# A segment softmax in a graph layer: penalties from node counts, one scan each way, one exchange of borders, exponential from PSUM

**Profile.** The page is one execution under the profiler, slowest core; times in us unless marked ns, Lnnn a source line. Parts: engine busy times, 40 slices in busy tenths (PEclk is TensorE's granted clock), DMA queues, the critical chain, the costliest instruction groups (busy, mean ns, idle before and its releaser), DMA issues. The chain is left out here.

```text
span 2150.2 us, 37434 instructions
## 1 busy us (share of the span) xinstructions
PE 1453.8 (68%) x6640; PEld 829.1 (39%) x6652; DVE 1465.3 (68%) x4166; ACT 603.6 (28%) x1336; POOL 1070.4 (50%) x1066
## 2 busy tenths in 40 slices
PE   1772676666666738886106888814887878887896
PEld 0331343333333426664104555512343433443453
DVE  4886655454544429998898989996556555655387
ACT  1651444444444400000104665500000000000243
POOL 3002677777777730000004888824777777777000
PEclk9995788888888955555657999966878887877898
DMA  5522888888887549994004777724333333334201
GB/s 116 141 74 76 271 310 301 292 290 300 287 300 270 201 145 341 335 329 147 0 0 150 213 212 213 223 65 138 105 105 104 105 104 105 105 105 99 31 25 36
DMA packets 248937, 363.81 MB, mean 169 GB/s; under 512 B 62423, under 2 KB 192240, under 8 KB 248804
## 3 DMA queue, kind: packets, MB, share of 16 engines
q0 software_dynamic: 53248, 156.99, 21.6%
q1 hardware_dynamic: 145330, 128.38, 19.8%
q10 hardware_dynamic: 50226, 76.90, 12.0%
HBM read 243.85 MB, written 124.89 MB: 171 GB/s over the span
## 5 line engine op out<-in xcount | busy, mean ns | idle before, releaser
L1187 POOL DMA_INDIRECT rows<-exchange_row,exchange_idx x416 | 424.4, 1020 | 160.8 <-issue 115.6
L1873 POOL DMA_INDIRECT neighbours_nbr<-h_rows,src_of x416 | 394.8, 949 | 179.0 <-issue 68.8
L1683 POOL TENSOR_TENSOR attend_msg<-attend_val,scores_or_h 128x512 f32<-128x512 f32 x208 | 213.4, 1058 | 416.7 <-DMA attend_val<-rows 392.0
L1910 PE MATMUL neighbours_nb_ps<-neighbours_nbr,neighbours_oh 128*128 128x272 f32 x832 | 297.5, 475 | 92.1 <-DMA neighbours_nbr<-h_rows,src_of 34.0
L1172 PE MATMUL exchange_psV<-tab,exchange_hot 128*128 x1248 | 317.0, 377 | 0.0
L1096 ACT ACTIVATE exchange_row<-exchange_psV 128x512 f32<-128x512 f32 x416 | 222.7, 604 | 301.4 <-DMA rows<-exchange_row,exchange_idx 198.8
L1962 DVE TENSOR_TENSOR acc<-acc,neighbours_nb_ps 128x272 f32 x416 | 179.0, 430 | 176.3 <-PE neighbours_nb_ps L1910 175.9
L1729 PE MATMUL attend_att_ps<-attend_msg,attend_oh 128*128 128x272 f32 x832 | 219.9, 414 | 47.6 <-DVE acc L1762 28.6
L1910 PEld LDWEIGHTS neighbours_nb_ps<-neighbours_nbr,neighbours_oh 128*128 128x128 f32 x832 | 152.9, 211 | 219.2 <-DVE neighbours_nbr L1948 166.2
L1410 PE MATMUL scores_psQ<-tab,scores_hot 128*128 x1248 | 179.5, 283 | 64.5 <-DVE scores_hot L1420 35.9
L1169 PE MATMUL exchange_psV<-parts,exchange_A6T 111*128 111x256 bf16 x416 | 130.0, 313 | 107.9 <-ACT exchange_row L1096 106.5
(11 more groups left out here) (330 smaller groups left out, 1979.4 us busy)
## 6 DMA issues: line engine op xcount, KB each, us to landing
attend_val<-rows SPq DMA_DIRECT2D x416, 128.0 KB, 2.4
scores_kq<-rows ACTq DMA_DIRECT2D x208, 128.0 KB
scores_kq<-rows SPq DMA_DIRECT2D x208, 128.0 KB, 3.9
scores_hot<-slotT SPq DMA_DIRECT2D x26, 512.0 KB
scores_or_h<-loT ACTq DMA_DIRECT2D x22, 512.0 KB
scores_or_h<-keyT ACTq DMA_DIRECT2D x22, 512.0 KB, 5.1
exchange_hot<-loD ACTq DMA_DIRECT2D x22, 512.0 KB, 6.2
exchange_rec_in<-planes SPq DMA_DIRECT2D x416, 2.0 KB
```

What stands on the lines that cost most here:

```text
L1187: pool.indirect_dma_start(out=s.rows, out_offset=bass.IndirectOffsetOnAxis(ap=idx[:, j // G % 4, j % G:j % G + 1], axis=0), in_=row[:, j % ...
L1683: pool.tensor_tensor(msg[:, half, q:q + 2, 0:DIM].rearrange("p g (h d) -> p g h d", h=H), val[:, group, q:q + 2, :].rearrange("p g (h d) - ...
L1873: pool.indirect_dma_start(out=nbr[j % TWO][:, 0:DIM], out_offset=None, in_=s.h_dram, in_offset=bass.IndirectOffsetOnAxis(ap=s.src_of[:, j: ...
L1910: pe.matmul(ps[q % 4][:, 0:LW], oh[:, half, q, :], nbr[half * G + q][:, :], start=True, stop=True).then_inc(summed, 1)
```

**Starting point.**

| what | before |
|---|---|
| median of 3 runs | 2149.96 us |
| profiled execution, its own time | 2152.02 us |
| its span | 2150.2 us |
| granted TensorE clock, mean of the span | 0.788 |
| TensorE busy | 1453.8 us (68%) |
| VectorE busy | 1465.3 us (68%) |
| ScalarE busy | 603.6 us (28%) |
| GpSimd busy | 1070.4 us (50%) |

**Computes.**

```python
N, E, H, D = 3125, 50000, 16, 8
qe = q[s] * SCALE + (edge_attr @ Wq_rpe + bq_rpe).reshape(e, H, D)
ke = k[t] + (edge_attr @ Wk_rpe + bk_rpe).reshape(e, H, D)
compat = einsum('ehd,ehd->eh', qe, ke)
m  = segment_max(compat, s, num_segments=n)
ex = exp(compat - m[s])
attn = ex / (segment_sum(ex, s, num_segments=n)[s] + EPS)
out  = segment_sum((v[t] * attn[..., None]).reshape(e, DIM), s, num_segments=n)
x = layernorm(x + out)     # then a second layer: neighbours' sum, GRU cell, layernorm
```

**Patch.** The kernel after works out the penalties at the end of the exchange, from running counts of nodes: two distances to the first and last node of a block, and one that is zero only where a node begins. While the scores are made, ScalarE widens each set to 16 heads and scales it by -1e30, TensorE turns it (39 turns of four matmuls, two of the eight PSUM banks), and ScalarE copies it out as bf16 over a used part of the table. Scores are written in the order of the turn. In the softmax stage one scan goes forward, in 13 pieces, and one backward; borders go out once for both directions; the carried values are put in by two elementwise passes; and ScalarE takes the exponential while it reads the turned differences from PSUM.

```diff
                 def slot_nodes():
                     dve.wait_ge(sums, 2)
-                    link(dve.tensor_tensor_scan(nodes, s.ones[:, 0:1].to_broadcast([P, J]), psR[1][:, 0:J], 0.0, ALU.mult, ALU.add))
-                    link(dve.tensor_tensor(nodes, nodes, psR[1][:, 0:J], ALU.subtract))
-                    link(dve.tensor_tensor(nodes, nodes, psR[0][:, 0:J], ALU.add))
+                    by_block = lambda a: a.rearrange("p (b g) -> p b g", g=NG)
+                    whole = lambda a: a.to_broadcast([P, G, NG])
+                    link(dve.tensor_tensor_scan(numbers, s.ones[:, 0:1].to_broadcast([P, J]), psR[1][:, 0:J], 0.0, ALU.mult, ALU.add))
+                    link(dve.tensor_tensor(first_of, numbers, psR[1][:, 0:J], ALU.subtract))
+                    link(dve.tensor_tensor(nodes, first_of, psR[0][:, 0:J], ALU.add))
+                    dve.tensor_tensor(by_block(s.marks[:, 0, :]), by_block(nodes), whole(by_block(first_of)[:, :, 0:1]),
+                                      ALU.subtract).then_inc(marked, 1)
+                    dve.tensor_tensor(by_block(s.marks[:, 1, :]), whole(by_block(numbers)[:, :, NG - 1:NG]), by_block(nodes),
+                                      ALU.subtract).then_inc(marked, 1)
+                    dve.scalar_tensor_tensor(out=s.marks[:, 2, :], in0=firsts, scalar=1.0, in1=s.okS[:, :], op0=ALU.add,
+                                             op1=ALU.subtract).then_inc(marked, 1)
+                    dve.wait_ge(marked, 2)
                     link(dve.tensor_tensor(nodes, nodes, s.base[0][:, :], ALU.subtract))
                     link(dve.tensor_tensor(nodes, nodes, s.okS[:, :], ALU.mult))
                     dve.tensor_scalar(s.relS[:, 0:J], nodes, -1.0, None, ALU.add).then_inc(rel_made, 1)
...
-        psQ = [pb(f"psQ{a}", [P, QUAD, DH], F32) for a in range(8)]
+        BANKS = 6
+        psQ = [pb(f"psQ{a}", [P, QUAD, DH], F32) for a in range(BANKS)]
+        psM = [pb(f"psM{a}", [P, QUAD, P], F32) for a in range(2)]
+        MARKS = 3 * (NG // QUAD)
+        rows_of = (s.first_seg, s.last_seg, s.pen[:, 0:NG * P].rearrange("p (g e) -> p g e", e=P))
+        marks_v = [s.marks[:, k, :].rearrange("p (b g) -> p g b", g=NG) for k in range(3)]
+        mark_rows = sb("mark_rows", [P, 2, QUAD, P], BF16)
+        mark_spread = sem("mark_spread")
+        mark_turned, mark_kept, pen_end = sem("mark_turned"), sem("mark_kept"), sem("pen_end")
...
+                def spread_marks(m):
+                    act.activation(mark_rows[:, m % 2, :, :].rearrange("p a (b h) -> p a b h", h=H),
+                                   marks_v[m % 3][:, m // 3 * QUAD:(m // 3 + 1) * QUAD, :, None].to_broadcast([P, QUAD, G, H]),
+                                   ACT.Copy, scale=-BIG).then_inc(mark_spread, 1)
+                spread_marks(0)
+                spread_marks(1)
                 for g in range(1, J // G, 2):
                     load_group(act, first, g)
+                    for m in range(max(g - 3, 0), min(g - 1, MARKS)):
+                        act.wait_ge(mark_turned, m + 1)
+                        k, at = m % 3, m // 3 * QUAD
+                        act.activation(rows_of[k][:, at:at + QUAD, :], psM[m % 2][:, :, :], ACT.Copy).then_inc(mark_kept, 1)
+                        if m + 2 < MARKS:
+                            spread_marks(m + 2)
             @block.tensor
             def _(pe):
                 tile = [pe.alloc_register(f"score_tile{q}") for q in range(G)]
+                def turn_marks(m):
+                    pe.wait_ge(mark_spread, m + 1)
+                    if m >= 2:
+                        pe.wait_ge(mark_kept, m - 1)
+                    for a in range(QUAD):
+                        last = pe.matmul(psM[m % 2][:, a, :], mark_rows[:, m % 2, a, :], s.ident_b[:, :], start=True, stop=True,
+                                         skip_group_check=True)
+                    last.then_inc(mark_turned, 1)
                 for j in range(J):
                     r, b = j // QUAD, j // SPAN
                     if j % G == 0:
                         pe.load(tile, s.tile_of[0][0:1, j:j + G])
                     if j % SPAN == 0:
                         pe.wait_ge(hot_made, b + 1)
-                    if j % QUAD == 0 and r >= 8:
-                        pe.wait_ge(added, r - 7)
+                    if j % 8 == 4 and j // 8 < MARKS:
+                        turn_marks(j // 8)
+                    if j % QUAD == 0 and r >= BANKS:
+                        pe.wait_ge(added, r - BANKS + 1)
                     t = pe.snap(tile[j % G], min_val=0, max_val=NT - 1)
                     for a in range(3):
-                        last = pe.matmul(psQ[r % 8][:, j % QUAD, :], hot[:, b % 3, j % SPAN * P:(j % SPAN + 1) * P],
+                        last = pe.matmul(psQ[r % BANKS][:, j % QUAD, :], hot[:, b % 3, j % SPAN * P:(j % SPAN + 1) * P],
                                          s.tab[:, bass.ds(t, 1), a, DIM + DH:], start=(a == 0), stop=(a == 2),
                                          skip_group_check=True)
...
                 def total(g):
                     dve.wait_ge(multiplied, 2 * g + 2)
-                    dve.tensor_reduce(s.score[:, g * G:(g + 1) * G, :],
-                                      prod[:, g % 2, :, :].rearrange("p g (h d) -> p g h d", d=D), AX_X, ALU.add).then_inc(summed, 1)
+                    split = [q for q in range(G + 1) if q in (0, G) or (g * G + q) % NG == 0]
+                    for q, end in zip(split, split[1:]):
+                        b, at = (g * G + q) // NG, (g * G + q) % NG
+                        last = dve.tensor_reduce(s.score_rows[:, at:at + end - q, b, :],
+                                                 prod[:, g % 2, q:end, :].rearrange("p g (h d) -> p g h d", d=D), AX_X, ALU.add)
+                    last.then_inc(summed, 1)
+                dve.memset(s.pen[:, NG * P:], -BIG).then_inc(pen_end, 1)
...
-                link(dve.tensor_scalar(less[:, :], s.relS[:, 0:J], 0.0, None, ALU.is_ge))
-                link(dve.scalar_tensor_tensor(out=s.validS[:, :], in0=s.relS[:, 0:J], scalar=P - 1.0, in1=less[:, :],
-                                              op0=ALU.is_le, op1=ALU.mult))
-                link(dve.tensor_tensor(s.src_key[:, :], s.relS[:, 0:J], s.base[0][:, :], ALU.add))
-                link(dve.tensor_scalar(less[:, :], s.validS[:, :], 1.0, BIG, ALU.subtract, ALU.mult))
-                for b in range(G):
-                    dve.tensor_tensor(by_row[:, :, b, :], score_v[:, b, :, :],
-                                      less_v[:, b, :, None].to_broadcast([P, NG, H]), ALU.add).then_inc(masked, 1)
...
-                    dve.tensor_copy(quad_row[:, r % 2, :].rearrange("p (g b h) -> p g b h", g=QUAD, h=H),
-                                    key_v[:, :, r * QUAD:(r + 1) * QUAD].rearrange("p b g -> p g b")[:, :, :, None]
-                                    .to_broadcast([P, QUAD, G, H])).then_inc(key_rows, 1)
-                dve.wait_ge(key_evicted, NG // QUAD)
...
-                link(dve.tensor_tensor(pen[:, 0:L], key[:, 1:L + 1], key[:, 0:L], ALU.not_equal))
-                link(dve.tensor_scalar(pen[:, 0:L], pen[:, 0:L], -BIG, None, ALU.mult))
-                link(dve.tensor_reduce(edge[:, 1:2], pen[:, 0:L], AX_X, ALU.min))
...
-                link(dve.tensor_tensor_scan(mx[:, :], pen[:, 0:L], sc[:, :], -BIG, ALU.add, ALU.max))
...
-                link(dve.tensor_tensor_scan(mx[:, :], pen[:, 0:L], sc[:, :], carried[:, 0:1], ALU.add, ALU.max))
...
-                link(dve.tensor_reduce(edge[:, 1:2], pen[:, 1:L + 1], AX_X, ALU.min))
-                link(dve.tensor_tensor_scan(key[:, 0:L][:, ::-1], pen[:, 1:L + 1][:, ::-1], mx[:, :][:, ::-1],
-                                            -BIG, ALU.add, ALU.max))
...
-                link(dve.tensor_tensor_scan(key[:, 0:L][:, ::-1], pen[:, 1:L + 1][:, ::-1], mx[:, :][:, ::-1],
-                                            carried[:, 1:2], ALU.add, ALU.max))
-                hand(dve.tensor_tensor(sc[:, :], sc[:, :], key[:, 0:L], ALU.subtract))
...
+                for r in range(R):
+                    dve.wait_ge(kept, r + 1)
+                    if r:
+                        dve.wait_ge(largest, r)
+                    dve.tensor_tensor_scan(mx[:, cols(r)], s.pen[:, cols(r)], sc[:, cols(r)],
+                                           -BIG if r == 0 else mx[:, r * QUAD * P - 1:r * QUAD * P], ALU.add, ALU.max).then_inc(largest, 1)
+                dve.wait_ge(largest, R)
+                dve.tensor_tensor_scan(mx[:, :][:, ::-1], s.pen[:, 1:L + 1][:, ::-1], mx[:, :][:, ::-1], -BIG, ALU.add,
+                                       ALU.max).then_inc(largest, 1)
...
+                link(dve.tensor_copy(edge[:, 1:2], mx[:, 0:1]))
+                dve.tensor_tensor(wide[:, :, :], blk[:, None, :].to_broadcast([P, 5, G]), edge[:, :, None].to_broadcast([P, 5, G]),
+                                  ALU.mult).then_inc(edges_made, 1)
```

(188 more changed lines are left out.)

20 lines of the change are left out of this document (6 added, 14 removed).

**After the run.** The edit saved 3.1% of the run time.

The kernel after took 2081.26 us (median of 4 runs, 2076.28 to 2089.05) against 2149.56 us: ratio 0.9687, 95% interval 0.9662 to 0.9712, 68 us less. The profiled execution of after is the slowest of its four runs (2089.05 us, span 2087.3 us); its span is 62.9 us shorter than before's.

A forecast was written before the change was run, and what follows sets the result against it. The prediction took the softmax stage's serial VectorE chain to add directly to the end time, and TensorE to pace the scores' stage. Its sum was 2150 - 74 (softmax) + 2 (new operations) + 18 (turns) = 2096 us, range 2070 to 2108.

The forecast's parts named there:

- one serial chain on VectorE: Softmax stage: 137.1 us of scans and passes that nothing else covers; the stage gives back about 74 us.
- The sum of the new stage: Softmax stage after: scores 2, forward scan 16.5, backward 14, exchange 3.5, three passes 25, tail 2; about 63 us.
- Three more operations ahead of the scores: Before the scores' stage: three more operations of 0.6 us each cost 2 us.
- TensorE paces the scores' groups: Scores' stage: VectorE's addition waits for TensorE's product; a group takes 3.40 us for 24 products and 0.62 us issue.
- the price of the turns: Scores' stage: four turns more per group at 0.142 us each, 22 us over 39 groups, 18 us in the sum.
- The forecast's alternative: Scores' stage: fuller TensorE gets the 2.4 GHz level, the 22 us and some VectorE waiting vanish; called less likely.
- fit beside its DMA issues: Scores' stage: ScalarE's new copies fit beside its DMA issues; no time was added for them in the likeliest case.

The follow-up runs named there:

- turns alone: Kernel before plus only four identity products in each of the first 39 score groups, six score banks, no widening, copies or waits: 2151.84 us, ratio 1.0004.
- turns doubled: Kernel after with the four matmuls of each penalty turn done twice into the same bank: 2083.38 us, ratio 0.9685 to before.

**Why the prediction was right, and which term was mis-sized.**

The forecast was 2096 us, from 2070 to 2108 us; the kernel took 2081.26 us. A turn below is the four matmuls of 128 columns that turn one set of penalties; 39 groups of the scores' stage have one each, between the two halves of their 24 score products.

- That the softmax stage is one serial chain on VectorE and that what leaves it leaves the end time: right, and the main cause of the measured outcome. The stage shrank from 137.1 to 63.9 us, 73.2 us, and the kernel by 68 us. The greatest part is the head: 46.5 us from the stage's start to the first scan became 1.8 us. The penalties arrive made, which took 17.8 us in three full-width passes before, the scores are no longer masked (7.6 us), and the scores are turned beside the pieces of the scan and no longer ahead of it; no run takes these parts from one another. With all turns of the penalties moved out from under the scores, behind the last group, 40.7 us lay open and the kernel took 2116.0 us, 34.8 us more. With second scans put back in place of the elementwise passes it took 2095.4 us, 14 us more, so the halved scans are the smaller part.
- The sum of the new stage, about 63 us: right within a microsecond (63.9). The parts were 1.8 us to the first scan (2 forecast), 17.9 for the forward scan in pieces (16.5, where 13 pieces at the 1.25 us it gives would be 16.3; a piece took 1.38 us), 14.0 backward (14), 3.0 for the exchange (3.5), 25.2 for three elementwise passes (25) and 2.1 for the tail (2). A scan costs 14.02 us over 6,656 columns where an elementwise operation costs 7.09 us, so the step from two scans to two elementwise passes is where that part gains. The Trainium skill, "DVE: opcode table, instruction layouts, handler registers and perf-mode slots", section "Datapath and trigger behaviour", says that the scan runs at half throughput because its previous result is routed back to an earlier stage, at the price of bubble cycles; the trace agrees, 14.02 to 7.09 us.
- Three more operations ahead of the scores, 2 us: about right (1.5 to 1.8 us).
- That TensorE paces the scores' groups: right; VectorE's additions wait for its products in the kernel before (3.9 us) and after (8.0 us). But it is TensorE's queue that sets the pace and not its array, which the forecast did not tell apart.
- The term that was mis-sized is the price of the turns: 0.142 us for each of the four matmuls, 0.57 us per group and 22 us over 39 groups, taken as 18 us. Measured, the stage grew by 5.3 us, and the first 39 groups by 5.2 us (158.3 to 163.5). The 0.142 us, 3.40 us over 24 score products, was read as the time of a matmul at the lower clock. It is the pace at which the queue gives the score products out: start to start they lie 0.124 or 0.147 us apart, in the kernel before at a granted clock of 0.52 and, with twice the turns, at 0.93 alike. A turn's matmul takes 0.107 us at the lower level (0.43 us for four) and 0.056 at the higher (0.45 us for eight), and the products behind it catch up: twelve take 1.49 us where the twelve ahead of the turn take 1.81. In the kernel before, the turns alone left the time at 2151.84 us (ratio 1.0004, 0.9993 to 1.0016).
- The forecast's alternative, that a higher granted clock makes the 22 us vanish: the clock did rise, from 0.52 to between 0.62 and 0.67 in the windows with turns, but that is not why the turns were cheap, since the score products do not follow the clock.
- What the 5 us are instead: two waits ahead of each turn and an increment behind it. Added to the turns alone, on counts long reached, they brought the first 39 groups from 158.5 to 163.5 us; ScalarE's 78 operations (a widening and a copy per turn), added without these waits, left them at 158.0 us, so that they do fit beside its DMA issues, as forecast.

With 5 in place of 18 us the forecast's sum is 2150 - 74 + 2 + 5 = 2083 us, 2 us from the median; the four runs spread from 2076 to 2089 us, so that the last 2 us tell nothing. The forecast was 15 us too long, nearly all of it this one term, and its range was wide enough to hold that.

The Trainium skill, "TensorE: Matmul & The Clock Gate", section "Wait — 56ns, not 53.3ns?", gives back-to-back matmuls of 128 columns as 106.7 ns apart at the lower level and 55.6 ns at the higher. The turns of these traces agree (0.107 and 0.056 us); the score products, at 0.124 or 0.147 us start to start, are at neither. The kernel before shows that spacing too, which is how one could have seen beforehand that something else paces them.

What stays open: what in the queue holds the score products at 0.124 and 0.147 us. Their table tile is addressed through a register and the turns' operands are not, which may be it, but no run gave the products fixed addresses. Nor did a run put the masking, the turns of the scores or the overlapped tail back alone.

**What to carry to other kernels.**

When a serial stage on one engine begins with work that depends only on data known earlier (here penalties from node counts), put that work under an earlier stage paced by another engine: 40.7 us of open time cost 5 us there. Before pricing extra matmuls by the mean of a row, ask whether the row is the array's time or the pace of issue: look at the spacing from start to start, and compare it with the same shape at both granted clocks. In a stage paced by TensorE's queue, count the waits that are added as well as the matmuls; 39 turns with their waits cost 5 us, without them nothing that could be measured.

**What the runs showed of the hardware that was not expected.**

- Score products with 128 columns, their table operand addressed through a register, went out 0.124 or 0.147 us apart at a granted clock of 0.52 (kernel before) and at 0.93 (turns doubled); behind a turn they followed at 0.107 or 0.056 us until they had caught up.
- Two reached waits and one increment per turn in TensorE's queue cost 0.13 us (5.0 us for 39), while four matmuls of 128x128 with fixed addresses in the same place cost nothing measurable.
- The granted clock stood at 0.52 in the scores' stage before, at 0.62 to 0.67 in the windows with turns of after, at about 0.70 with the turns alone and at 0.86 to 0.93 with the turns doubled, and the groups' time did not follow it (158.3, 163.5, 158.5 and 164.5 us for the first 39).
